# Down projection of pairs of groups by seven half-size block products in place of eight

## What was changed

Two groups form a pair. Their rows and the inner dimension are cut in halves: A11 and A12 are the two halves of the first group's whole numbers, A21 and A22 those of the second's; B11, B12, B21, B22 are the quarters of wd. The down product of a pair, eight products of 16 matmuls before, becomes seven (Strassen's scheme): A11(B12-B22), (A11+A12)B22, A22(B21-B11), (A11+A22)(B11+B22), (A12-A22)(B21+B22), (A21+A22)B11, (A21-A11)(B11+B12), in this order. The sums of wd are made once, on GpSimd and VectorE, during the first three groups; those of gqT on VectorE for each pair, during the gate and up blocks of the group behind the pair. Each product has one of four banks and is added by VectorE, scaled with either sign, to one or two quarters of the pair's rows xf, which are loaded a second time. All sums are whole numbers that the types hold without rounding. TensorE's order becomes gate and up of each group, and behind each even group from 2 on the down product of the pair before it; the input of group g + 1 is quantized behind the sixth block of group g. The two quantizations write their first step in place, as 16-bit floats.

```diff
@@ -109,9 +109,9 @@
             wg = B("wg_s", [128, 8, FF], F8)
             wu = B("wu_s", [128, 8, FF], F8)
             wd = B("wd_s", [128, 32, D], F8)
-            x1 = [B("x1_%d" % i, [128, 1024], F32) for i in range(4)]
+            xh = [B("xh%d" % i, [128, 1024], F32) for i in range(2)]
+            xf = [B("xf%d" % i, [128, 1024], F32) for i in range(2)]
             hh = B("hh", [128, 1024], F32)
-            hq = B("hq", [128, 1024], F16)
             hqb = B("hqb", [128, 1024], BF16)
             hqT = [B("hqT%d" % i, [128, 8, 128], BF16) for i in range(2)]
             bst2 = B("bst2", [128, 12], F32)
@@ -123,12 +123,14 @@
             dqu = B("dqu", [128, 2], F32)
             gmx = B("gmx", [128, 8], F32)
             gsc = B("gsc", [128, 8], F32)
-            dqd = B("dqd", [128, 2], F32)
+            dqd = B("dqd", [128, 4], F32)
+            ndq = B("ndq", [128, 4], F32)
+            sil = [B("sil%d" % i, [128, 512], F32) for i in range(2)]
             gu = [B("gu%d" % i, [128, FF], F32) for i in range(2)]
-            gq = B("gq", [128, FF], F16)
             gqb = B("gqb", [128, FF], BF16)
-            gqT = B("gqT", [128, 32, 128], BF16)
-            sil = [B("sil%d" % i, [128, 512], F32) for i in range(2)]
+            gqT = B("gqT", [128, 2, 32, 128], BF16)
+            gs = B("gs", [128, 3, 16, 128], BF16)
+            ws = B("ws", [128, 3, 16, 512], F8)
         ps = es.enter_context(nc.psum_tensor("ps", [128, 4096], F32))
         def bank(b, k=1):
...
+        MORDER = [3, 5, 4, 1, 7, 2, 6]
+        INTO = {1: ((0, 0, 1), (1, 1, 1)), 2: ((1, 0, 1), (1, 1, -1)), 3: ((0, 1, 1), (1, 1, 1)),
+                4: ((0, 0, 1), (1, 0, 1)), 5: ((0, 1, 1), (0, 0, -1)), 6: ((1, 1, 1),),
+                7: ((0, 0, 1),)}
+
+        def a_of(i, kc):
+            return {1: gs[:, 0, kc, :], 2: gs[:, 1, kc, :], 3: gqT[:, 0, kc, :],
+                    4: gqT[:, 1, 16 + kc, :], 5: gs[:, 2, kc, :], 6: gqT[:, 1, kc, :],
+                    7: gqT[:, 0, 16 + kc, :]}[i]
+
+        def b_of(i, kc):
+            return {1: ws[:, 0, kc, :], 2: wd[:, kc, 0:512], 3: wd[:, kc, 512:1024],
+                    4: wd[:, 16 + kc, 0:512], 5: wd[:, 16 + kc, 512:1024], 6: ws[:, 1, kc, :],
+                    7: ws[:, 2, kc, :]}[i]
...
             def tr_g(g):
                 sy.wait_ge(v_gqb, g + 1)
-                if g >= 1:
-                    sy.wait_ge(p_dn, g)
-                sy.dma_start_transpose(out=gqT[:], in_=gqb[:]).then_inc(q_gT, 16)
+                if g >= 2:
+                    sy.wait_ge(p_dn, 7 * (g // 2))
+                sy.dma_start_transpose(out=gqT[:, g % 2, :, :], in_=gqb[:]).then_inc(q_gT[g % 2], 16)
+
+            def load_xh(g):
+                sy.wait_ge(s_h, g - 1)
+                sy.dma_start(out=xh[g % 2][:], in_=rows(x1_h, g)).then_inc(q_xh[g % 2], 16)
+
+            def load_xf(p):
+                for i in range(2):
+                    if p >= 1:
+                        sy.wait_ge(q_out[i], 16 * p)
+                    sy.dma_start(out=xf[i][:], in_=rows(x1_h, 2 * p + i)).then_inc(q_xf[i], 16)
+
+            def store_out(p):
+                for i in range(2):
+                    sy.wait_ge(v_dn, 7 * p + 5 + 2 * i)
+                    sy.dma_start(out=rows(out_h, 2 * p + i), in_=xf[i][:]).then_inc(q_out[i], 16)
...
-            tr_g(0)
-            for g in range(NG):
-                if g >= 1:
-                    sy.wait_ge(v_out, g)
-                    sy.dma_start(out=rows(out_h, g - 1), in_=x1[(g - 1) % 4][:]
-                                 ).then_inc(q_out[(g - 1) % 4], 16)
-                    if g + 2 < NG:
-                        if g >= 2:
-                            sy.wait_ge(q_out[(g - 2) % 4], 16 * ((g - 2) // 4 + 1))
-                        sy.dma_start(out=x1[(g + 2) % 4][:], in_=rows(x1_h, g + 2)
-                                     ).then_inc(q_x1[(g + 2) % 4], 16)
-                if g + 2 < NG:
-                    tr_h(g + 2)
+            load_xh(2)
+            load_xf(0)
+            load_xh(3)
+            for g in range(1, NG):
+                tr_g(g - 1)
+                if g % 2 and g >= 3:
+                    store_out((g - 3) // 2)
                 if g + 1 < NG:
-                    tr_g(g + 1)
-            sy.wait_ge(v_out, NG)
-            sy.dma_start(out=rows(out_h, NG - 1), in_=x1[(NG - 1) % 4][:]
-                         ).then_inc(q_out[(NG - 1) % 4], 16)
-            for i in range(4):
-                sy.wait_ge(q_out[i], 16 * (NG // 4))
+                    tr_h(g + 1)
+                if g + 3 < NG:
+                    load_xh(g + 3)
+                if g % 2 and g >= 3:
+                    load_xf((g - 1) // 2)
+            tr_g(NG - 1)
+            store_out(NG // 2 - 1)
+            for i in range(2):
+                sy.wait_ge(q_out[i], 16 * (NG // 2))
...
+            gp.wait_ge(q_w8[2], 16)
+            gp.wait_ge(v_x1, 4 * NT)
+            for i in range(2):
+                gp.wait_ge(q_x1st[i], 16 * NT)
+            for q in range(4):
+                k = slice(4 * q, 4 * q + 4)
+                gp.tensor_tensor(ws[:, 1, k, :], wd[:, k, 0:512], wd[:, k, 512:1024], ALU.add,
+                                 saturate=False).then_inc(g_ws, 1)
+            for q in range(4):
+                k = slice(4 * q, 4 * q + 4)
+                gp.tensor_tensor(ws[:, 0, k, :], wd[:, k, 0:512],
+                                 wd[:, 16 + 4 * q:20 + 4 * q, 512:1024], ALU.add,
+                                 saturate=False).then_inc(g_ws, 1)
...
-            for fc in range(8):
-                silu(0, fc)
             for g in range(NG):
                 for fc in range(8):
-                    if g + 1 < NG:
-                        silu(g + 1, fc)
-                    if fc == 2 and g + 2 < NG:
-                        ln2(g + 2)
-                    if fc == 4 and g + 2 < NG:
-                        h_apply(g + 2)
+                    silu(g, fc)
+                    if g >= 1 and fc == 2 and g + 1 < NG:
+                        ln2(g + 1)
+                    if g >= 1 and fc == 4 and g + 1 < NG:
+                        h_apply(g + 1)
...
-                v.tensor_scalar(hq[:], hh[:], hmx[:, 3:4], RND, ALU.mult, ALU.add)
                 if g >= 1:
                     v.wait_ge(q_hT, 16 * g)
-                v.drain()
-                v.tensor_scalar(hqb[:], hq[:], -RND, None, ALU.add).then_inc(v_hqb, 1)
+                v.tensor_scalar(hqb[:].bitcast(F16), hh[:], hmx[:, 3:4], RND, ALU.mult, ALU.add)
+                v.drain()
+                v.tensor_scalar(hqb[:], hqb[:].bitcast(F16), -RND, None, ALU.add).then_inc(v_hqb, 1)
...
-                v.tensor_mul(dqd[:, g % 2:g % 2 + 1], gsc[:, 1:2], wsc[:, 8:9])
+                v.tensor_mul(dqd[:, g % 4:g % 4 + 1], gsc[:, 1:2], wsc[:, 8:9])
                 v.drain()
                 v.tensor_scalar(gsc[:, 3:4], gsc[:, 2:3], 127.0, None, ALU.mult)
+                v.tensor_scalar(ndq[:, g % 4:g % 4 + 1], dqd[:, g % 4:g % 4 + 1], -1.0, None, ALU.mult)
+                if g >= 1:
+                    v.wait_ge(q_gT[(g - 1) % 2], 16 * ((g - 1) // 2 + 1))
                 v.drain()
                 for hf in range(2):
-                    v.tensor_scalar(gq[:, hf * 2048:(hf + 1) * 2048],
+                    v.tensor_scalar(gqb[:, hf * 2048:(hf + 1) * 2048].bitcast(F16),
                                     gu[g % 2][:, hf * 2048:(hf + 1) * 2048],
                                     gsc[:, 3:4], RND, ALU.mult, ALU.add)
-                if g >= 1:
-                    v.wait_ge(q_gT, 16 * g)
-                v.drain()
-                v.tensor_scalar(gqb[:], gq[:], -RND, None, ALU.add).then_inc(v_gqb, 1)
-
-            def final(g):
-                v.wait_ge(p_dn, g + 1)
-                v.scalar_tensor_tensor(x1[g % 4][:], bank(4, 2), dqd[:, g % 2:g % 2 + 1],
-                                       x1[g % 4][:], ALU.mult, ALU.add).then_inc(v_out, 1)
-
-            for fc in range(8):
-                prod(0, fc)
-            g_quant(0)
+                v.drain()
+                v.tensor_scalar(gqb[:], gqb[:].bitcast(F16), -RND, None, ALU.add).then_inc(v_gqb, 1)
+
+            def w_sum(i):
+                if i == 0:
+                    v.wait_ge(q_w8[2], 16)
+                    for r in range(2):
+                        v.wait_ge(q_x1st[r], 16 * NT)
+                q = i % 4
+                k, l = slice(4 * q, 4 * q + 4), slice(16 + 4 * q, 20 + 4 * q)
+                if i < 4:
+                    v.tensor_tensor(ws[:, 2, k, :], wd[:, l, 0:512], wd[:, l, 512:1024], ALU.add,
+                                    saturate=False).then_inc(v_ws, 1)
+                elif i < 8:
+                    v.wait_ge(v_ws, q + 1)
+                    v.tensor_tensor(wd[:, l, 0:512], wd[:, l, 0:512], wd[:, k, 0:512], ALU.subtract,
+                                    saturate=False).then_inc(v_ws, 1)
+                else:
+                    v.wait_ge(g_ws, q + 1)
```

(132 more changed lines are left out.)

## The program it belongs to

```python
def _layernorm(x):           # over the last axis, eps 1e-5
    ...
def _act_quant(x):           # per row of x
    scale = 127.0 / clip(max(abs(x), axis=-1), 1e-5)
    return clip(round(x * scale), -128.0, 127.0) / scale
def _weight_quant(w):        # one scale for the matrix, levels -1, 0, 1
    scale = 1.0 / clip(mean(abs(w)), 1e-5)
    return clip(round(w * scale), -1.0, 1.0) / scale
def _bitlinear(x, w):
    return einsum('bsi,oi->bso', _act_quant(x), _weight_quant(w))
def _L0_ffn_ref(x, w_gate, w_up, w_down):   # hidden 1024, inner 4096
    gate = silu(_bitlinear(x, w_gate))
    up = _bitlinear(x, w_up)
    return _bitlinear(gate * up, w_down)

x = L0_attn_x                               # 16 x 2048 x 1024, float32
x = x + _L0_attn_ref(_layernorm(x), ...)    # RWKV-6 attention, 16 heads of 64
x = x + _L0_ffn_ref(_layernorm(x), w_gate, w_up, w_down)
```

## Baseline

| | |
|---|---|
| time, median of 3 runs | 2506.67 us (2504.65 to 2545.91) |
| time of the profiled execution | 2496.36 us |
| span of its slowest core (core 0) | 2494.8 us |
| spans of the 8 cores | 2468.6 to 2494.8 us |
| busy: TensorE, VectorE, ScalarE | 2189.4, 1539.2, 956.9 us (88%, 62%, 38%) |
| TensorE busy from 2300 to 2400 us, granted clock | 100.00 us, 1.00 |
| VectorE busy from 2300 to 2400 us | 49.97 us |
| VectorE, accumulation of down, 128x1024 f32 (L934) | 1283 ns each, 32 of them |
| VectorE, product of a block, 128x512 f32 (L907) | 749 ns each |
| VectorE, bf16 difference of 128x2048 in the attention (L656) | 1231 ns each |

### Its profile

One profiled execution on the slowest core, in us unless ns is written; L12 is line 12 of the kernel. 1 busy time (PEld: TensorE's weight loads), 2 busy tenths in 40 slices (PEclk: granted clock), 3 DMA queues, 4 the chain that ended last, 5 costly groups with the idle time before them and its releaser, 6 DMA issues.

```text
span 2494.8 us, 43162 instructions; the slowest of 8 cores (2468.6 to 2494.8 us)
## 1 busy us (share of the span) xinstructions
PE 2189.4 (88%) x15620; PEld 1164.4 (47%) x15746; DVE 1539.2 (62%) x2740; ACT 956.9 (38%) x1534; POOL 173.8 (7%) x304
## 2 busy tenths in 40 slices
PE   3588888877888777848999999999999999999998
PEld 1355555554555554524444444444444444444443
DVE  4678888777878888855545454545454545454542
ACT  3266666656666666632212121212121212121210
POOL 1011111101122222210000000000000000000000
PEclk9789999999898888968999999999999999999999
DMA  9866776655667655582222222222222222222221
GB/s 187 171 178 171 198 193 197 189 163 116 168 179 192 173 170 175 170 278 92 56 61 53 63 52 63 51 59 56 57 57 57 58 58 57 58 57 54 61 58 44
DMA packets 300769, 284.07 MB, mean 114 GB/s; under 512 B 240912, under 2 KB 245264, under 8 KB 300560
## 3 DMA queue, kind: packets, MB, share of 16 engines
q1 hardware_dynamic: 262992, 155.46, 25.6%
q0 software_dynamic: 37568, 125.85, 17.7%
HBM read 184.79 MB, written 46.14 MB: 93 GB/s over the span
## 4 chain that ended last, share of the span: by engine, by line
PE 60%; DVE 11%; DMA 9%; issue 7%; ACT 5%; DVEq 3%; SPq 2%; ACTq 2%; POOL 0%; POOLq 0%
PE ps L1228 28%; PE ps L1239 18%; PE ps L974 4%; PE ps L989 4%; DMA x<-x 3%; SPq L266 2%; DVE mix L666 2%; DVE bst L633 1%; PE ps L1030 1%; ACTq L469 1%; DMA stg<-wdt 1%; PE ps L1140 1%; PE ps L1009 1%; PE ps L1058 1%; DVEq L634 1%
## 5 line engine op out<-in xcount | busy, mean ns | idle before, releaser
L552 ACT ACTIVATE sil<-ps,dqg 128x512 f32<-128x512 f32 x256 | 174.0, 687 | 886.2 <-PE ps L1228 883.8
L1228 PE MATMUL ps<-wg_s,hqT 128*128 128x512 fp8e4 x2048 | 483.9, 379 | 5.0 <-DVE gu L907 2.5
L1228 PE MATMUL ps<-wu_s,hqT 128*128 128x512 fp8e4 x2048 | 483.9, 379 | 0.0
L1239 PE MATMUL ps<-wd_s,gqT 128*128 128x512 fp8e4 x2048 | 448.6, 380 | 7.0 <-DMA gqT<-gqb 7.0
L907 DVE SCALAR_TENSOR_TENSOR gu<-ps,dqu,sil 128x512 f32<-128x512 f32 x256 | 191.8, 749 | 307.7 <-PE ps L1228 226.5
L1239 PEld LDWEIGHTS ps<-wd_s,gqT 128*128 128x128 bf16 x2048 | 200.5, 98 | 250.0 <-issue 9.3
L1228 PEld LDWEIGHTS ps<-wg_s,hqT 128*128 128x128 bf16 x2048 | 199.0, 98 | 250.9 <-issue 13.5
L1228 PEld LDWEIGHTS ps<-wu_s,hqT 128*128 128x128 bf16 x2048 | 200.1, 98 | 241.9
L974 PE MATMUL ps<-Ww,mix 128*128 128x512 bf16 x482 | 151.9, 472 | 135.1 <-DVE sf L748 92.1
L666 DVE SCALAR_TENSOR_TENSOR mix<-dx,cf_s,xT 128x256 bf16<-128x256 bf16 x512 | 213.8, 478 | 2.3 <-issue 0.2
L934 DVE SCALAR_TENSOR_TENSOR x<-ps,dqd,x 128x1024 f32<-128x1024 f32 x32 | 41.1, 1283 | 247.8 <-PE ps L1239 247.8
(11 more groups left out here) (109 smaller groups left out, 2617.4 us busy)
## 6 DMA issues: line engine op xcount, KB each, us to landing
stg<-wgt POOLq DMA_DIRECT2D x64, 512.0 KB, 6.0
stg<-wut POOLq DMA_DIRECT2D x64, 512.0 KB, 6.2
stg<-wdt POOLq DMA_DIRECT2D x64, 512.0 KB, 5.3
xin<-x SPq DMA_DIRECT2D x32, 512.0 KB, 6.8
xres<-x SPq DMA_DIRECT2D x32, 512.0 KB, 7.5
x<-xres SPq DMA_DIRECT2D x32, 512.0 KB, 3.4
x<-x SPq DMA_DIRECT2D x32, 512.0 KB, 5.2
out<-x SPq DMA_DIRECT2D x32, 512.0 KB, 3.2
```

The lines of the kernel that those rows point to most:

```text
L552: sc.activation(sil[fc % 2][:], bank(fc % 2), AF.Silu, scale=dqg[:, g % 2:g % 2 + 1]).then_inc(s_sil, 1)
L1228: i = t.matmul(bank(b), hqT[g % 2][:, kc, :], w[:, kc, fc * 512:(fc + 1) * 512], start=(kc == 0), stop=(kc == 7))
L1239: i = t.matmul(bank(4 + hf), gqT[:, kc, :], wd[:, kc, hf * 512:(hf + 1) * 512], start=(kc == 0), stop=(kc == 31))
```

## Timing with the edit

About level: a run takes 0.33% less time than it did.

The kernel after takes 2495.05 us (median of 6 runs, lowest 2493.25) against 2504.16 us before beside it: a ratio of 0.9967, with an interval of 0.9952 to 0.9981. It is faster by 0.3%, some 8 us, which is clear of the noise but within 2%; the forecast was 25 us.

The account below looks back on a forecast made before the run. The prediction took TensorE to set the end in the feed-forward half: 55 us of matmuls removed, less 24 for input waits, 2 for weight sums and 4 at the end, gives 25 us, so 2480 us, range 2456 to 2502.

Parts of the forecast that it names:

- weight sums: At the start of the feed-forward half: sums of weights have three groups of time and cost about 2 us.
- The matmuls removed: Down products of group pairs: 112 matmuls in place of 128, 256 fewer, all on the path, at 0.215 us: 55 us saved.
- The wait for the next group's input: After 15 odd groups: input transposed at 29.0 us, TensorE done at 27.6; 1.6 us idle each, 24 us given back.
- VectorE causes no further wait: Steady pairs: VectorE falls some 5 us behind in even groups, but the seven products, 24 us, let it catch up.
- The end: After the last groups: the pair waits for the last transpose, 6.7 us, then restarts slowly; some 4 us more stalls than before.

## Review

### Why the forecast of 2480 us was wrong in its size

**The main cause.** The change removes 55.2 us of matmuls and gives 42.7 of them back in waits and slower matmuls of TensorE; the part that was not foreseen is the making of the weight sums in the first three groups. With all these sums left out the feed-forward half took 1312.4 us in place of 1332.4, 20.0 us less, and the whole kernel 0.9898 of the time before in place of 0.9967. The forecast had given them about 2 us, since they "have three groups of time". That is the step that failed, for two reasons:

- GpSimd and VectorE held each other up. VectorE's sums lasted 4.48 us while GpSimd made its own, and 2.28 us when GpSimd began later or made none; GpSimd's lasted 3.82 us alone and up to 5.87 beside VectorE. With GpSimd's sums alone left out the time from the first gate matmul to the first down product fell from 104.9 to 92.7 us (by the median core from 104.6 to 93.9); with none at all it was 85.3.
- Time until the result is wanted says nothing about an engine that works in order. VectorE made the sums ahead of the products that free TensorE's banks; with 4.48 us for a sum and 0.75 + 0.69 us for the product of a block and its maximum, a block took VectorE 5.83 us (the three overlap a little) where TensorE's takes 3.45. The sums were on time for the first down product, but each pushed back a product on which the next gate matmul waited. Behind the longest of these waits, 7.16 us, sixteen matmuls also took 6.35 us in place of 3.45, so about 3 of the 20 us are a lower clock. Without GpSimd, VectorE's sums still cost 7 to 9 us of this kind (92.7 against 85.3 us, by the median core 93.9 against 85.4).

The Trainium skill states in SBUF — State Buffer, section "SBUF: two separate sides", that VectorE and GpSimd share a pair of ports as an exclusive lock, held for a whole instruction, which VectorE takes when it runs in a two-port mode, or when it has two inputs in SBUF and GpSimd's instruction reads SBUF. The traces here agree with the lock rather than a mere slowing: each of VectorE's four sums beside GpSimd ended 2.15 to 2.16 us after one of GpSimd's, a product of two single numbers took 3.47 us in place of 0.14 beside GpSimd, and two one-input steps of quantizing took 9.24 us in place of 2.48. VectorE's product that reads the accumulator memory stayed at 0.74 us.

**The matmuls removed: right.** 256 at 0.215 us were forecast as 55 us. At full speed the seven products last 24.17 us a pair, 386.7 us for the 16 pairs, where the 32 down products before took 13.81 us each, 441.9 us: 55.2 us.

**The wait for the next group's input: right in place, a little short.** The forecast was 1.6 us after each of 15 odd groups, 24 us. It came after each of the 15, 26.4 us in all by the profile, with the pairs 81.2 us long and more against 79.43 of pure matmuls. The fourteen pairs from the first down product on cost 1140.5 us against 14 x 79.43 = 1112.0, so 28.5 us, and the first wait 2.0 more. Behind one of these waits the clock was lower too: that pair took 83.2 us, and the eight matmuls behind the wait 3.45 us in place of 1.89.

But this wait was not simply to be had back. With TensorE given another input that lay ready, and no order changed, a pair still took 80.10 to 80.47 us; with VectorE's and ScalarE's steps for the input a block earlier, 80.50 us, where 79.43 would be pure matmuls. Behind it VectorE's quantization of gu, which for an odd group falls under the next gate product, holds a product up. The forecast's sentence that VectorE causes no further wait was right only because the wait for the input was longer.

**The end: the sign was wrong, the size small.** 4 us more of stalls were forecast. From the end of the last gate and up blocks to the end of the core 35.2 us passed (2457.47 to 2492.7), 24.2 of them matmuls, so 11.0 us of other time; before it was 40.7 us (2454.15 to 2494.8) with 27.6 of matmuls, 13.0 us. So the end lost 2.0 us less than before. TensorE waited 4.64 us there for VectorE's first sum of gqT, which stands in VectorE's order behind the quantization of the last group; before it had waited 6.99 us for the last transpose. The lines of TensorE, before and after:

```profile
2454.15 13.98 PE L1239 MATMUL ps<-wd_s,gqT 128*128 128x512 fp8e4 x64
```

```profile
2457.47 3.62 PE L1354 MATMUL ps<-wd_s,gqT 128*128 128x512 fp8e4 x16
2465.73 5.76 PE L1354 MATMUL ps<-wd_s,gs 128*128 128x512 fp8e4 x16 [4.64 <-DVE gs L1007]
```

**The sum.** Idle or slowed time of TensorE in the feed-forward half, the end included, on the slowest core of each profile: before 1344.9 - 1326.1 (32 x 27.63 + 441.9) = 18.8 us; after 22.0 up to the first down product (20.0 for the weight sums, 2.0 for the first wait for an input), 28.5 in the pairs, 11.0 at the end, 61.5 us. Of the 55.2 us, 42.7 are given back and 12.5 remain (1344.9 to 1332.4 measured). Term by term, as a change of the time in us:

| term | forecast | measured |
|---|---|---|
| matmuls removed | -55 | -55.2 |
| wait for the next group's input, 15 times | +24 | +30.5 |
| sums of the weights | +2 | +20.0 |
| end | +4 | -2.0 |
| other short stalls of the kernel before (18.8 less 13.0 at its end) | none | -5.8 |
| sum | -25 | -12.5 |

The end and the other stalls came out better than forecast for reasons that the forecast does not name; without this luck the miss would have been larger. The whole time, which also hangs on when each core leaves the attention, fell by some 8 us by the ratio, 9.1 us by the medians.

**What stays open.** With both losses treated at once (no sums, the input a block earlier) the half still took 1302.2 us, 31 more than its 1270.9 us of matmuls; 11 of them are short waits for VectorE's products. An order of VectorE that avoids these was not tried, nor were VectorE's weight sums moved to a place where it has time to spare.

### What to carry to other kernels

- Fewer matmuls pay only as far as the engines around them can make room: here a scheme that saves one product in eight took out 55.2 us of matmuls and made the half 12.5 us shorter, since the sums it needs went to the engine that frees TensorE's banks. Price each added instruction against the block in which it stands, not against the time until its result is used.
- Work handed to GpSimd is not free for VectorE when both work on tensors in on-chip memory: look in the trace for VectorE's instructions that are longer in GpSimd's stretch than elsewhere.
- A wait that is removed uncovers the next; before reckoning on its whole length, ask what the other engines would do if it were gone.

### What the runs showed of the hardware

- Beside GpSimd's sums of 2048 8-bit floats (3.82 us alone), VectorE's sum of the same size took 4.48 us, once 5.54, instead of 2.28 us, and in the worst case a product of two single numbers 3.47 instead of 0.14 us. GpSimd's sum in turn took up to 5.87 us.
- A sum or difference of 2048 numbers took VectorE 1.22 us with 16-bit floats and 2.28 us with 8-bit floats: the smaller type is the slower one. The Trainium skill says in VectorE: DVE Perf Modes, section "Mode 2×_1P — pack two bf16 into one 32-bit read", that this mode, two results per cycle, requires a 16-bit type; the trace agrees with its 1.22 against 2.28 us.
- After a wait of 7.16 us the granted clock of TensorE fell to about half, 1.2 in place of 2.4 GHz, for some 6 us, and cost about 3 us more (a window of the kernel after: length, busy us and instructions by engine, granted clock):

```profile
1208.10:1214.50 6.40, 6.40 (x17) 2.25 (x18) 5.58 (x7) 1.26 (x2) 0.00 (x0) 0.54 0.87 164
```

- The length of a wait alone did not decide this: on the slowest core a wait of 1.96 us for hqT was followed by eight matmuls near half speed, one of 2.39 us by eight at full speed. Over the eight cores 15 of 120 such waits were followed by slower matmuls.

```profile
1725.86 3.45 PE L1334 MATMUL ps<-wg_s,hqT 128*128 128x512 fp8e4 x8 [1.96 <-DMA hqT<-hqb]
...
1890.76 1.89 PE L1334 MATMUL ps<-wg_s,hqT 128*128 128x512 fp8e4 x8 [2.39 <-DMA hqT<-hqb]
```
